# Attention values as the stationary operand in 32-column tiles, with the softmax sums taken from the Exp instructions

## What was changed

The masked values become the stationary operand, 32 columns (one pair of heads) at a time, and the transposed probabilities move, 128 columns at a time. Pair t writes 32 partitions of PSUM at 32 x (t mod 4), columns 128 x (t div 4), so the result has one row per feature and one column per query. A chunk that touches two pairs is multiplied twice: 17 multiplies per tile in place of 10. The column of ones goes; the Exp instructions accumulate the sums of each head (`accum_out`). The sums are inverted on VectorE (`sum_inv`), spread to 16 columns per head on GpSimd (`sum_each`), transposed on TensorE (`sums_T`, right behind the values) and copied to SBUF on ScalarE (`sum_out`). `att_norm` multiplies the values in PSUM by that and writes `attT` directly; `att_T` and `att_out` go. Setup: four slots per chunk in place of three, and the values' rows spread over two more PSUM areas. In the loop x_T comes behind both halves of the values.

```diff
 SC = (NH * S + P - 1) // P
-SLOTS = 3
-VW = HD + 1
+SLOTS = 4
+SHIFTS = 3
+ROWS_A = 8
+PAIRW = 2 * HD
...
 
-    return min(c * P // S, NH - SLOTS)
+    return min(c * P // S // 2 * 2, NH - SLOTS)
+
+
+def head_pairs(c):
+
+    return range(c * P // S // 2, min((c + 1) * P, NH * S) // S // 2 + 1) if c < SC - 1 else range(NH // 2 - 1, NH // 2)
 
...
                 for k in range(GH):
                     hd = g * GH + k
                     ins = act.activation(probs[:, p, hd * S:(hd + 1) * S], psS[g % 2][:, k * S:(k + 1) * S],
-                                         ACT.Exp, bias=negmax[:, p, hd:hd + 1])
+                                         ACT.Exp, bias=negmax[:, p, hd:hd + 1], accum_out=rsum[:, p, hd:hd + 1])
                     if hd == 8 * P // S:
                         ins.then_inc(s_px, 1)
                 ins.then_inc(s_ex, 1)
...
-            def att_out(n, p):
-                done(act, b_atT, 1, n)
-                done(act, b_wo, 1, n - 2)
-                act.activation(attT[:, p], psT[1][:, 0:KC * P], ACT.Copy).then_inc(b_atTs, 1)
+            def sum_out(n, p):
+                done(act, b_rcT, 1, n)
+                done(act, b_at, 1, n - 2)
+                act.activation(rinvT[:, p], psT[1][:, 0:KC * P], ACT.Copy).then_inc(b_rcTs, 1)
 
             def x_hi(n, p):
                 done(act, c_xT, 1, n)
...
                 q_rounded(i + 1, pq)
+                sum_out(i - 1, pb)
                 h_magic(i - 3 - LAG, pd)
                 x_hi(i - 2 - LAG, pc)
                 exps(i, ps, 1)
                 tanh(i - 2 - LAG, pc, 0)
-                att_out(i - 1, pb)
                 exps(i, ps, 2)
                 tanh(i - 2 - LAG, pc, 1)
...
 
+            def sum_inv(n, p):
+                done(dve, s_ex, NG, n)
+                done(dve, b_rcE, 1, n - 2)
+                dve.reciprocal(rinv[:, p], rsum[:, p]).then_inc(b_rc, 1)
+
             def att_norm(n, p):
-                o = psO[1][:, 0:NH * VW].rearrange("p (h v) -> p h v", v=VW)
+
                 done(dve, b_pv, 1, n)
-                dve.reciprocal(rsum[:, p], o[:, :, HD]).then_inc(b_rc, 1)
-                done(dve, b_rc, 1, n)
-                done(dve, b_atT, 1, n - 2)
-                dve.tensor_tensor(att[:, p].rearrange("p (h v) -> p h v", v=HD), o[:, :, 0:HD],
-                                  rsum[:, p].unsqueeze(2).to_broadcast([P, NH, HD]), ALU.mult).then_inc(b_at, 1)
+                done(dve, b_rcTs, 1, n)
+                done(dve, b_wo, 1, n - 2)
+                dve.tensor_tensor(attT[:, p], psO[1][:, 0:KC * P], rinvT[:, p], ALU.mult).then_inc(b_at, 1)
 
             def x1_sum(n, p):
...
                 maxima(i, ps, 1)
+                sum_inv(i - 1, pb)
                 x_add(i - 2 - LAG)
                 norm_q_stats(i + 2, ps)
                 x_sub(i - 2 - LAG)
...
                 pool.tensor_tensor(blocks(ha[:, p]), blocks(h[:, p]), per_block(hr[:, p], HB), ALU.mult).then_inc(d_a, 1)
+
+            def sum_each(n, p):
+
+                done(pool, b_rc, 1, n)
+                done(pool, b_rcT, 1, n - 2)
+                pool.tensor_tensor(rinvE[:, p].rearrange("p (h d) -> p h d", d=HD),
+                                   rinv[:, p].unsqueeze(2).to_broadcast([P, NH, HD]),
+                                   one[:, :].unsqueeze(2).to_broadcast([P, NH, HD]), ALU.mult).then_inc(b_rcE, 1)
 
             def add_bias(n):
...
                 rstd(q_mv, q_ve, q_rstd, q_xn, mv1, ve1, rstd1, i + 2, ps)
+                sum_each(i - 1, pb)
                 h_quant(i - 3 - LAG, pd)
                 rstd(b_mv, b_ve, b_rstd, b_xn, mv2, ve2, rstd2, i - 1 - LAG, pb)
                 h_ratio(i - 2 - LAG, pc)
...
 
+                if just(n, 0) and c0 == 0:
+                    pe.wait_ge(s_vb, B)
                 for c in range(c0, c1):
                     if c % 4 == 0:
                         done(pe, b_pTs, 3, n, c // 4 + 1)
-                    at = head_base(c) * VW
-                    ins = pe.matmul(psO[1][:, at:at + SLOTS * VW], pT[:, p, c * P:(c + 1) * P], vblk[:, p, c, :],
-                                    start=(c == 0), stop=(c == SC - 1), skip_group_check=True)
+                    for t in head_pairs(c):
+                        j, at = t % 4, (2 * t - head_base(c)) * HD
+                        ins = pe.matmul(psO[1][j * PAIRW:(j + 1) * PAIRW, t // 4 * P:(t // 4 + 1) * P],
+                                        vblk[:, p, c, at:at + PAIRW], pT[:, p, c * P:(c + 1) * P],
+                                        start=(t // 4 == 0 and c == 2 * t * S // P), stop=(c == min((2 * t + 2) * S - 1, NH * S - 1) // P),
+                                        skip_group_check=True)
                 return ins
 
             DOWN = [*range(4, HC), *range(4)]
...
                     pe.wait_ge(s_kTs, KC)
-                free(pe, (d_hTs, 2, n - 5 - LAG, 1), (b_atTs, 1, n - 3, 1), (q_xnTs, 1, n - 1, 1))
+                free(pe, (d_hTs, 2, n - 5 - LAG, 1), (b_rcTs, 1, n - 3, 1), (q_xnTs, 1, n - 1, 1))
                 turn(psT[1], xn[:, p], KC).then_inc(q_xnT, 1)
 
...
 
-            def att_T(n, p):
-                done(pe, b_at, 1, n)
+            def sums_T(n, p):
+                done(pe, b_rcE, 1, n)
                 free(pe, (b_pTs, 3, n, 3))
-                turn(psT[1], att[:, p], KC).then_inc(b_atT, 1)
+                turn(psT[1], rinvE[:, p], KC).then_inc(b_rcT, 1)
 
             def attention_out(n, p):
                 if just(n, 0):
                     pe.wait_ge(l_wo, 16)
-                done(pe, b_atTs, 1, n)
+                done(pe, b_at, 1, n)
                 free(pe, (q_lo, KC, n + 2, KC), (b_x1, 1, n - 1, 1))
                 for k in range(KC):
                     ins = pe.matmul(psO[0][:, 0:D], attT[:, p, k * P:(k + 1) * P], wo[:, k, :], start=(k == 0),
...
                 values_a(i - 1, pb)
+                values_b(i - 1, pb)
+                sums_T(i - 1, pb)
                 x_T(i - 2 - LAG, pc)
-                values_b(i - 1, pb)
                 scores(i, ps, 2)
                 gate_up(i - 2 - LAG, pc, 0)
-                att_T(i - 1, pb)
                 gate_up(i - 2 - LAG, pc, 1)
                 attention_out(i - 1, pb)
                 scores(i, ps, 3)
```

More of the change, by code:

```diff
@@ L82, in constants @@
     kmask = (row[:, None] // HD == np.arange(HPC)[None, :]).astype(np.float32)
-    vmask = np.zeros((P, SC, SLOTS, VW), np.float32)
+    vmask = np.zeros((P, SC, SLOTS, HD), np.float32)
     for c in range(SC):
@@ L87, in constants @@
             vmask[:, c, j, :] = ((r // S == head_base(c) + j) & (r < NH * S))[:, None]
-    return ident, kmask, vmask.reshape(P, SC * SLOTS * VW)
+    return ident, kmask, vmask.reshape(P, SC * SLOTS * HD)
 def build(nc, x, ctx, g_x, g_f, Wq, bq, Wk, bk, Wv, bv, Wo, bo, Wg, Wu, Wd, ident_c, kmask_c, vmask_c, out):
@@ L102, in build @@
         kmask = sb("kmask", [P, HPC])
-        vblk = sb("vblk", [P, B, SC, SLOTS * VW])
+        vblk = sb("vblk", [P, B, SC, SLOTS * HD])
         wq = sb("wq", [P, KC, D])
@@ L118, in build @@
         below1 = sb("below1", [P, 1])
+        one = sb("one", [P, 1])
         scratch = sb("scratch", [P, 6])
@@ L121, in build @@
         ctxT = sb("ctxT", [P, KC, B, S])
-        rows = sb("rows", [S, SLOTS * S])
+        rows = sb("rows", [S, SHIFTS * S])
         vs = sb("vs", [S, B, D])
@@ L156, in build @@
         rsum = sb("rsum", [P, 2, NH])
-        att = sb("att", [P, 2, D])
+        rinv = sb("rinv", [P, 2, NH])
+        rinvE = sb("rinvE", [P, 2, D])
+        rinvT = sb("rinvT", [P, 2, KC * P])
         attT = sb("attT", [P, 2, KC * P])
@@ L212, in build @@
         s_sc, s_mx, s_ex, s_px = sem("s_sc"), sem("s_mx"), sem("s_ex"), sem("s_px")
-        (b_pT, b_pTs, b_pv, b_rc, b_at, b_atT, b_atTs, b_wo, b_x1, b_st, b_mv, b_ve, b_rstd, b_xn, b_max,
+        (b_pT, b_pTs, b_pv, b_rc, b_rcE, b_at, b_rcT, b_rcTs, b_wo, b_x1, b_st, b_mv, b_ve, b_rstd, b_xn, b_max,
          b_scale, b_inv, b_a, b_c, b_t, b_r, b_q) = [
-            sem(n) for n in ("b_pT", "b_pTs", "b_pv", "b_rc", "b_at", "b_atT", "b_atTs", "b_wo", "b_x1",
+            sem(n) for n in ("b_pT", "b_pTs", "b_pv", "b_rc", "b_rcE", "b_at", "b_rcT", "b_rcTs", "b_wo", "b_x1",
                              "b_st", "b_mv", "b_ve", "b_rstd", "b_xn", "b_max", "b_scale", "b_inv", "b_a", "b_c",
@@ L410, in exps @@
                     done(act, b_pT, 3, n - 2)
+                    done(act, b_rc, 1, n - 2)
                 for k in range(GH):
@@ L509, in head @@
                 weights_c(2)
+                sum_out(0, 0)
                 q_rounded(2, 0)
@@ L512, in head @@
                 exps(1, 1, 1)
-                att_out(0, 0)
                 weights_hi(0)
@@ L524, in head @@
                 exps(2, 0, 0)
+                sum_out(1, 1)
                 exps(2, 0, 1)
@@ L528, in head @@
                 weights_c(4)
-                att_out(1, 1)
                 probs_out(2, 0, 0)
@@ L538, in head @@
                 exps(3, 1, 0)
+                sum_out(2, 0)
```

(80 more changed lines are left out.)

## The computation

```python
def attn(queries, keys, values):              # queries: layernorm(x), keys = values: ctx
    q = heads(queries @ Wq + bq); k = heads(keys @ Wk + bk); v = heads(values @ Wv + bv)
    scores = einsum('bhld,bhsd->bhls', q, k) * SCALE
    weights = softmax(scores, axis=-1)
    out = einsum('bhls,bhsd->bhld', weights, v)
    return merge(out) @ Wo + bo
def ffn(x):                                   # fp4_linear rounds both operands in blocks of 16
    return fp4_linear(silu(fp4_linear(x, w_gate)) * fp4_linear(x, w_up), w_down)
x = x + tanh(g_xattn[0]) * attn(layernorm(x), ctx, ctx)
x = x + tanh(g_ffn[0]) * ffn(layernorm(x))
```

## Where the time went without the edit

| | |
|---|---|
| time, median of 3 runs | 293.65 us (293.38 to 294.12) |
| profiled execution, span | 297.4 us |
| TensorE matmul busy | 271.2 us (91%), 1634 instructions |
| TensorE weight load busy | 239.6 us (81%) |
| VectorE busy | 249.3 us (84%) |
| ScalarE busy | 164.9 us (55%) |
| GpSimd busy | 132.3 us (44%) |
| chain that ended last, by engine | PE 46%, DVE 16%, issue 16%, POOL 15% |

### Profiler output for the unedited kernel

One profiled execution on the slowest core, in us unless ns is written; L12 is line 12 of the kernel. 1 busy time (PEld: TensorE's weight loads), 2 busy tenths in 40 slices (PEclk: granted clock), 3 DMA queues, 4 the chain that ended last, 5 costly groups with the idle time before them and its releaser, 6 DMA issues.

```text
span 297.4 us, 5649 instructions
## 1 busy us (share of the span) xinstructions
PE 271.2 (91%) x1634; PEld 239.6 (81%) x1634; DVE 249.3 (84%) x713; ACT 164.9 (55%) x534; POOL 132.3 (44%) x161
## 2 busy tenths in 40 slices
PE   3499996899999999999999999999999999859876
PEld 2349995899999898898989898988897998648654
DVE  1767759899999698787878787879999998999991
ACT  1145367689686547575757575655665664332321
POOL 0564527543438332354545444456444437433710
PEclk9999999899999999999999999999999999999979
DMA  4991000000000000000000000000000000000001
GB/s 100 320 367 48 1 1 0 2 0 2 2 1 2 18 2 18 3 19 0 18 0 18 0 18 0 18 0 20 1 20 1 18 2 19 0 18 2 18 18 35
DMA packets 9051, 8.54 MB, mean 29 GB/s; under 512 B 1580, under 2 KB 8775, under 8 KB 9031
## 3 DMA queue, kind: packets, MB, share of 16 engines
q1 hardware_dynamic: 7255, 7.50, 8.0%
q10 hardware_dynamic: 1776, 0.79, 1.0%
HBM read 6.19 MB, written 2.10 MB: 28 GB/s over the span
## 4 chain that ended last, share of the span: by engine, by line
PE 46%; DVE 16%; issue 16%; POOL 15%; DMA 2%; ACT 2%; SPq 0%; POOLq 0%; DVEq 0%; ACTq 0%
PE psO L1694 8%; PE psT L1700 8%; PE psO L1686 8%; POOL ha L1473 5%; POOL hq L1476 5%; PE psO L1717 4%; DVE ha L880 3%; PE psG L1609 3%; DMA X<-in_x 2%; PE psS L1652 2%; PE psG L1673 2%; PE psG L1677 2%; PE psG L1672 2%; PE psS L1655 2%; PE psS L1658 2%
## 5 line engine op out<-in xcount | busy, mean ns | idle before, releaser
L413 ACT ACTIVATE probs<-psS,negmax 128x77 f32<-128x77 f32 x256 | 60.5, 341 | 11.2 <-DVE negmax L836 11.2
L1694 PE MATMUL psO<-wdT,hT 128*128 128x256 f32 x192 | 46.5, 393 | 2.9 <-DVE X L884 2.2
L1694 PEld LDWEIGHTS psO<-wdT,hT 128*128 128x128 f32 x192 | 36.1, 196 | 9.7 <-DVE X L884 2.8
L1672 PE MATMUL psG<-wgh,xqh 128*128 128x512 f32 (+1 forms) x96 | 38.7, 404 | 4.2 <-DVE h L853 2.9
L1686 PE MATMUL psO<-vblk,pT 128*128 128x51 f32 x320 | 38.9, 274 | 0.5 <-DVE X L884 0.5
L1686 PEld LDWEIGHTS psO<-vblk,pT 128*128 128x128 f32 x320 | 38.4, 195 | 0.9 <-DVE X L884 0.9
L1473 POOL TENSOR_TENSOR ha<-hc,ha 128x704 f32<-128x704 bf16 x15 | 23.7, 1582 | 33.5 <-DVE ha L880 33.5
L1673 PE MATMUL psG<-wgl,xqh 128*128 128x512 f32 (+1 forms) x96 | 35.9, 374 | 0.0
L836 DVE TENSOR_REDUCE negmax<-psS 128x4 f32<-128x308 f32 x64 | 28.6, 469 | 6.8 <-PE psS L1658 6.5
L440 ACT ACTIVATE pT<-psT 128x512 f32<-128x512 f32 (+1 forms) x48 | 24.5, 526 | 16.7 <-PE psT L1700 16.3
L486 ACT ACTIVATE th<-psG 128x256 f32<-128x256 f32 (+1 forms) x48 | 17.5, 370 | 28.3 <-PE psG L1677 28.1
(11 more groups left out here) (117 smaller groups left out, 631.4 us busy)
## 6 DMA issues: line engine op xcount, KB each, us to landing
out_x<-X SPq DMA_DIRECT2D x16, 128.0 KB, 1.7
X<-in_x SPq DMA_DIRECT2D x2, 512.0 KB, 9.4
wraw<-in_L_ffn_w_down SPq DMA_DIRECT2D x1, 704.0 KB, 9.6
wraw<-in_L_ffn_w_gate ACTq DMA_DIRECT2D x1, 640.0 KB, 10.1
wraw<-in_L_ffn_w_up SPq DMA_DIRECT2D x1, 640.0 KB, 9.0
X<-in_x SPq DMA_DIRECT2D x4, 128.0 KB, 7.2
X<-in_x SPq DMA_DIRECT2D x2, 256.0 KB, 8.6
vblk<-in_vmask SPq DMA_DIRECT2D x2, 255.0 KB, 7.2
```

What stands on the lines that cost most here:

```text
L413: ins = act.activation(probs[:, p, hd * S:(hd + 1) * S], psS[g % 2][:, k * S:(k + 1) * S], ACT.Exp, bias=negmax[:, p, hd:hd + 1])
L1672: pe.matmul(o, xqh[:, p, k], wgh[:, k, at:at + w], start=(k == 0), stop=False)
L1694: return pe.matmul(psO[1][:, 0:D], hT[:, p, c * P:(c + 1) * P], wdT[:, c, :], start=(c == first), stop=(c == last))
```

## Expected

The prediction took TensorE to bound the loop, busy 117.90 of 120 us; 13 tiles at 2.1 us (27 us) plus perhaps 2 us in the head, added to 293.65 us, gave 322 us, range 304 to 340.

## Measured

Slower: a run takes 16.3% more time than it did.

The changed kernel takes 343.34 us as the median of 4 runs (341.01 to 346.02); the kernel before takes 293.88 us beside it. The ratio is 1.163 (95% interval 1.155 to 1.171): slower by some 49 us, above the range that was forecast.

A forecast was written before the change was run, and what follows sets the result against it.

The forecast's parts named there:

- 13 tiles at 2.1 us: Whole kernel: some 13 of the 16 tiles pay the later gate_up start, near 2.1 us each, 27 us.
- GpSimd's weight work in the head: Head: TensorE may also wait for this work on GpSimd, perhaps 2 us more.
- The chain in the loop: Loop: spread inverse, transposition, copy, hidden rounding and xqh delay gate_up from 161.43 to about 163.8, near 2.1 us a tile net.
- The values: TensorE: 34 instructions replace 20, about 1.7 us more a tile if serial; less or a gain if 32-column tiles overlap.
- The rival that forecast 271 us: TensorE: tiles overlap fourfold, saving 1.4 us a tile, and the side path arrives in time; 271 us at best; faster 0.09.

## Review

### Why the forecast had the direction right and the size too small

The main cause of the measured slowdown is the new way of the softmax sums through four engines that each work in a fixed order. Taking it out, with all else as changed, brought the kernel from 343.3 to 298.8 us, from 1.163 to 1.016 of the time before. Some two thirds of that is the place of its instructions in the engines' orders: with every instruction kept and only moved, the kernel took 316.3 us (1.067). How the rest divides between the orders in the head and the tail and the side path's own work isn't shown.

**The steps that failed: the accumulation, left out of the sum, and the price of the head and the tail.** The forecast added 13 tiles at 2.1 us and 2 us for GpSimd's weight work in the head: 29 us, where 49 were measured.

Some 12 of the missing 20 us are the accumulation. The forecast had no price for taking the sums in the Exp instructions. Each of the 256 Exps got a read of 220 ns behind it, and a group of four went from 0.97 to 1.33 us (a timeline before, and the chain of work that ended last after):

```profile
158.03 0.97 ACT L413 ACTIVATE probs<-psS,negmax 128x77 f32<-128x77 f32 x4
247.50 1.33 ACT probs L424 x8
```

With the accumulation alone taken out the kernel took 330.6 us (1.121), and with it taken out where the side path was out as well 290.0 in place of 298.8 us: 9 to 13 us. Without it the time would have been within the range that was forecast (304 to 340 us).

The other 8 us are the head and the tail. With 7 of the 13 tiles up to tile 12, the forecast's sum had 6 x 2.1 + 2 = 15 us for both. The changed kernel was 17.3 us late at the output projection of tile 5, and lost 8.5 us more from tile 12 to tile 15 and 1.4 us behind it, 27 us together; with the accumulation taken out it was still 13.7, 5.0 and 1.3, 20 us together, against a trace before that is itself some 6 us long. The loop then lost 11.7 us, 3 less than the forecast's 15. In the head each handoff was put behind unrelated work: one wait of TensorE for the spread sums lasted 4.8 us, and ScalarE and VectorE stood behind it. VectorE also waited for the last Exp of a tile before it could invert the sums, 8.3 us in 4 places in the head and 5.9 us in 3 in the tail. With the sums only placed earlier in the orders of the loop and the head, tile 5 gained 6 us; without the side path it gained 21.

**The chain in the loop: right in its steps, its size partly by luck.** The forecast followed GpSimd's rstd, the spreading behind it, the transposition on TensorE, and on ScalarE the copy, the rounding of the FFN's hidden values and the rounding of its input (xqh) that gate_up waits for, and had 2.1 us a tile. The period rose from 15.1 to 17.3 us, 2.2 us, and TensorE waited 1.35 us a tile for the spread sums and 0.85 for xqh. But from the end of rstd to gate_up the chain took 2.6 us and not the 3.1 of the forecast: the spreading was priced by a bias addition of the same size at 0.91 us and took 0.61. And with the accumulation taken out the period was 16.9 us, so 0.4 of the 2.2 us come from what the forecast left out. The two errors about balance.

**The values: wrong, with little effect.** The forecast took 34 instructions at 0.12 us one after the other, 1.7 us more a tile. They took 1.34 us, 1.1 us less than before. As the forecast said, this changes little while the sums come later anyway: TensorE was done with the values early and waited. With the side path and the accumulation both out, the saving is seen, but the kernel is only at 0.985 of the time before (290.0 us), since TensorE then waits 0.67 us a tile for the FFN's rounding on the other engines. The rival that forecast 271 us had the price of the values nearly right (1.0 us); it failed because the sums didn't arrive in time.

**The clock: not in the forecast, and the smaller part.** The mean granted clock was 0.944 after, 0.989 before and 0.988 without the side path. Two stretches, gate_up in two loop iterations of the changed kernel (stretch, its length, TensorE's busy time and instructions, granted clock, DMA share, GB/s):

```profile
152.00:156.40 4.40, 4.40 (x12) 0.61 0.00 0
170.40:173.30 2.90, 2.89 (x13) 1.00 0.00 0
```

TensorE had waited 2.3 and 2.2 us, in two places each, just ahead of them, so the wait alone didn't decide. At 0.61, mostly the lower level of 1.2 GHz, the same two gate_up pieces last 1.5 us longer, and that iteration's spread sums come 18.4 us before those of the next in place of 17.3. The loss of the other iterations, at 1.00, isn't the clock's.

The head can be divided by TensorE's busy time. Up to the output projection of tile 5, before, after and without the side path (same columns), then a stretch at the lower level in the head of the changed kernel and eight instructions of the query projection in it:

```profile
0.00:106.96 106.96, 93.48 (x563) 0.98 0.20 60
0.00:124.26 124.26, 92.29 (x647) 0.92 0.17 53
0.00:103.19 103.19, 84.70 (x634) 0.98 0.20 64
...
53.04:59.87 6.83, 4.04 (x17) 0.50 0.00 0
...
56.31 1.92 PE L1769 MATMUL psO<-xnT,wq 128*128 128x128 f32 x8
```

Of the 21.1 us that the side path costs there, 13.5 are idle time of TensorE (32.0 against 18.5 us) and 7.6 busy time. The eight took 1.92 us at 0.50, and in the loop 1.06 at 1.00, so 0.45 of such time is lost. Up to tile 5 TensorE was busy for 17.6 us at 0.50 after and for 3.4 without the side path, which makes some 6 us: an estimate of what the clock adds directly. Over the whole span it is 34.5 against 6.8 us, some 12 of the 46 us between the two traces; 31 are idle time (68.4 against 37.3 us). No run here held the clock and changed the waits, so what made the clock fall stays open.

### What to carry to other kernels

A side path that is "off the critical path" by its data is on it as soon as one of its instructions stands, in the fixed order of an engine, ahead of work that the bound engine needs; follow each handoff through the order of every engine it visits, and do it again for the head and the tail, whose orders differ. Price also what a changed instruction does on its own engine, as the accumulation behind each Exp here (12 us). Produce such a value as soon as its inputs are there, and put its consumers late enough that none waits. A saving on the bound engine is worth only what the next engine's slack allows: here 0.35 of 1.1 us a tile.

### What the hardware showed that was not expected

Matmuls with 32 stationary columns and 128 moving columns follow each other far closer than with 128 stationary columns. With the modelled 0.27 us of the last one taken off, 34 instructions in 1.34 us start some 0.03 us apart, and eight with 128 stationary columns, in 1.06 us, 0.11 apart. Their modelled times sum to 544 x 0.287 = 156 us in 23.5 us of busy time; since the ends are modelled, this alone doesn't prove that many run at once. The Trainium skill, TensorEngine Tiling (Array Packing), Key Properties, says that different tiles can run loads and matmuls in parallel; the pace in this trace fits that, but no run here sets multiplies to different tiles against multiplies to the same one.

On ScalarE an Exp of 128x77 with accumulation is followed by a separate read of the accumulator, 192 to 276 ns in the trace, of which about 0.09 us (a quarter of 1.33 - 0.97) lengthens each Exp; the rest overlaps.
